# Top-k attention: masks made on scores by key, inside the counting of the next head pair, and five evaluations in place of six

**Trace summary.** How to read it: one execution, slowest core, us unless ns; L and a number is a source line. 1 busy time by engine, 2 the same in 40 slices (tenths; PEclk the granted TensorE clock), 3 DMA queues, 4 the chain that set the end, 5 groups by cost and what they waited for, 6 DMA issues and landing times.

```text
span 11703.6 us, 151199 instructions
## 1 busy us (share of the span) xinstructions
PE 8326.0 (71%) x39528; PEld 3039.3 (26%) x39528; DVE 7408.8 (63%) x12675; ACT 5440.6 (46%) x7132; POOL 3380.1 (29%) x1519
## 2 busy tenths in 40 slices
PE   9889984236988998424698899842369889984236
PEld 3222222133322222213332222221333222222133
DVE  5367756774537775677453777567745377757774
ACT  2335545762233554576223455457622345545762
POOL 4635440000463544000046354400004635440000
PEclk8989996567898999666789899965678889996667
DMA  0000000000000000000000000000000000000000
GB/s 21 11 12 1 1 1 0 0 1 0 15 11 12 1 1 1 0 0 1 0 15 12 11 1 1 1 1 0 1 3 12 13 10 1 1 1 1 0 1 8
DMA packets 20500, 54.21 MB, mean 5 GB/s; under 512 B 6304, under 2 KB 6304, under 8 KB 18592
## 3 DMA queue, kind: packets, MB, share of 16 engines
q1 hardware_dynamic: 10656, 33.14, 0.9%
q10 hardware_dynamic: 9216, 12.60, 0.5%
HBM read 12.16 MB, written 8.39 MB: 2 GB/s over the span
## 4 chain that ended last, share of the span: by engine, by line
PE 61%; DVE 14%; issue 13%; ACT 5%; POOL 3%; DVEq 2%; ACTq 2%; DMA 1%; POOLq 0%; SPq 0%; PEldq 0%
PE PS L322 17%; PE PS L343 9%; PE PS L351 6%; DVE SM L1027 5%; PE PS L592 4%; ACT ARENA L856 3%; PE PS L307 3%; PE PS L583 2%; POOL ARENA L967 2%; PE PS L308 2%; DVE ARENA L1289 2%; PE PS L314 1%; PE PS L315 1%; PE PS L403 1%; PE PS L690 1%
## 5 line engine op out<-in xcount | busy, mean ns | idle before, releaser
L1027 DVE TENSOR_REDUCE SM<-PS 128x1 f32<-128x512 f32 x5120 | 3397.8, 688 | 1564.6 <-PE PS L343 955.5
L715 ACT ACTIVATE ARENA<-PS 128x1024 f32<-128x1024 f32 x2560 | 2615.3, 1023 | 3242.6 <-PE PS L351 1946.1
L991 POOL TENSOR_TENSOR ARENA<-ARENA 128x1024 f32<-128x1024 f32 x896 | 2112.7, 2358 | 2379.1 <-ACT ARENA L715 1837.1
L343 PE MATMUL PS<-ARENA 96*128 96x512 f16 x4096 | 1607.7, 404 | 325.5 <-DVE SM L1027 250.1
L322 PE MATMUL PS<-ARENA 128*32 128x512 f32 (+1 forms) x10240 | 1662.4, 615 | 68.2 <-ACT ARENA L715 61.1
L573 PE MATMUL PS<-K,SM 128*1 128x1 f32 x32 | 3.0, 164 | 2011.2 <-DVE SM L1318 2011.2
L967 POOL TENSOR_TENSOR ARENA<-ARENA 128x1024 f32<-128x1024 f32 x480 | 1128.1, 2350 | 1044.4 <-ACT ARENA L715 1020.7
L1001 POOL COPY ARENA<-X 128x512 f32<-128x512 f32 x32 | 19.4, 613 | 4399.7 <-DVEq L269 4266.7
L351 PE MATMUL PS<-ARENA 98*128 (+1 forms) x4096 | 1242.8, 386 | 7.6 <-DVE ARENA L1042 3.5
L856 ACT ACTIVATE ARENA<-ARENA 128x1024 f16<-128x1024 f32 x864 | 979.3, 1135 | 258.6 <-DVE ARENA L1269 181.4
L343 PEld LDWEIGHTS PS<-ARENA 96*128 (+1 forms) x4096 | 376.1, 97 | 2163.5 <-issue 1786.4
(11 more groups left out here) (258 smaller groups left out, 9897.0 us busy)
## 6 DMA issues: line engine op xcount, KB each, us to landing
ARENA<-XIN SPq DMA_DIRECT2D x192, 64.0 KB, 2.1
ARENA<-XIN ACTq DMA_DIRECT2D x192, 64.0 KB, 2.1
XIN<-x_dram SPq DMA_DIRECT2D x4, 2048.0 KB, 12.9
out_dram<-X SPq DMA_DIRECT2D x4, 2048.0 KB, 8.1
W<-weights_dram SPq DMA_DIRECT2D x1, 2211.5 KB, 8.1
K<-consts_dram SPq DMA_DIRECT2D x1, 1472.0 KB, 11.2
```

What stands on the lines that cost most here:

```text
L343: return mm(PS[:, t % 2, :], QS[h][0:96, bass.ds(col + r * BLK, BLK)], KS[h][0:96, chunk(m)], start=True, stop=True)
L715: go(P[s % 4].rearrange("p (i n) -> p i n", i=2), PS[:, 2 + 2 * (s % 2):4 + 2 * (s % 2), :], ACT.Exp, scale=scale).then_inc(L.p_ready, 1)
L991: nc.gpsimd.tensor_tensor(PSUMS[j % 3], P[2 * j % 4], P[(2 * j + 1) % 4], ALU.add).then_inc(L1.p_summed, 1)
L1027: v.tensor_reduce(MX[:, t // 8, t % 8:t % 8 + 1], PS[:, t % 2, :], AX.X, ALU.max).then_inc(L.tile_free, 1)
```

**Timings so far.**

| what | value |
|---|---|
| time, median of three (lowest to highest) | 11723.59 us (11721.57 to 11728.18) |
| time of the profiled execution | 11705.15 us |
| its span | 11703.6 us |
| PE busy (matmul) | 8326.0 us, 71% |
| DVE busy | 7408.8 us, 63% |
| ACT (ScalarE) busy | 5440.6 us, 46% |
| POOL (GpSimd) busy | 3380.1 us, 29% |
| span of the four head pairs of the first batch (1821.5 to 2632.3 us) | 810.8 us |

**Task.**

```python
q = _l2norm(q)
k = _l2norm(k)
attn = jnp.einsum('bhnd,bhmd->bhnm', q, k) * scale
attn = jnp.clip(attn, -32.0, 32.0)
k_num = max(int(N * K_RATIO), 1)
if k_num < N:
    _, idx = jax.lax.top_k(attn, k_num)
    flat_attn = attn.reshape(-1, N)
    rows = jnp.arange(flat_attn.shape[0])[:, None]
    mask = jnp.zeros(flat_attn.shape, dtype=bool).at[rows, idx.reshape(-1, k_num)].set(True)
    attn = jnp.where(mask.reshape(attn.shape), attn, jnp.float32(-1000000000.0))
attn = jax.nn.softmax(attn, axis=-1)
out = jnp.einsum('bhnm,bhmd->bhnd', attn, v)
```

**Modification.**

- The transposes of masked probabilities go. The threshold of each row, split into two fp16 numbers, is transposed into two more rows of the query operand, and TensorE computes the scores again with keys on the partitions and the threshold already subtracted (`rows_by_key`). ScalarE exponentiates them, which scales each query's row by a factor that the division takes out, and DVE sets to zero what was below the threshold (`cut_off`).
- This is done for pair r - 1 while pair r is counted: three tiles of 16 in each evaluation, the last four behind the evaluations. The last pair's masks come after all pairs.
- Counted are five evaluations in place of six. DVE counts five tiles in the first, and six or seven in the others. The first step takes its slope from the spread of 256 of the 1,024 scores of each row, in place of a constant.
- The heads of pair r + 1 are split while DVE takes the largest eight of pair r. The eight stage barriers within the pairs go (26 stages become 18).
- The sums of the probabilities come from columns of ones in the values' operand, and are spread over the channels by four matmuls (`zsel`).

The core of the diff (removed lines are mostly left out, since the functions of before stand above):

```diff
-        QS2 = [area(64 + 2 * i, 2, FP16) for i in range(2)]
-        KS2 = [area(68 + 2 * i, 2, FP16) for i in range(2)]
-        QKN = area(72, 8)
-        VT2 = area(80, 16).rearrange("p (j h o) -> p j h o", j=8, h=H2)
...
+        KS2 = [[area(72 + 4 * n + 2 * i, 2, FP16) for i in range(2)] for n in range(2)]
+        QKN = area(80, 8)
+        VT2 = area(88, 8).rearrange("p (j h o) -> p j h o", j=8, h=H2)
         LL = area(96, 4)
...
-        EVALS = 7
-        BY_DVE = 7
+        EVALS = 6
         AIM = 4.5
-        BY_ACT = 16 - BY_DVE
-        ACT_PASSES = (EVALS - 1) * BY_ACT + 16 + 16
-        SLOPE = 0.0625 * 2.5066 / N2
+        NEAREST = 3.6
...
+        def by_dve(r, e):
+            return 5 if e == 0 else 6 if r >= 1 and e >= 1 else 7
...
+        FOURS = (0, 4, 8, 12, 15, 16)
+        EXPS = [range(3 * e, 3 * e + 3) for e in range(5)]
+        SAMPLE, TYPICAL = 256, 0.035
+        MARGIN = 2.0 ** -22
+        SLOPE = 2.5066 / N2
...
-        STAGES = 26
+        STAGES = 18
...
+                def select(r):
...
+                def rows_by_key(r):
...
+                        if d < 16:
+                            i, j = d // 8, d % 8
...
+                            if d >= 3:
+                                pe.wait_ge(p2_made, b * 64 + (16 * r + d - 2))
+                            for m in range(2):
+                                last = mm(PS[:, 2 + 2 * (d % 3) + m, :], KS2[r % 2][i][0:98, j * BLK:(j + 1) * BLK],
+                                          QS2[r % 2][i][0:98, chunk(m)], start=True, stop=True)
                             last.then_inc(x2_made, 1)
...
+                        if d % 2 == 1 and d >= 3:
+                            i, j = (d - 2) // 8, (d - 2) % 8
+                            pe.wait_ge(p2_made, b * 64 + (16 * r + d - 1))
+                            for n in range(2):
...
+                                    last = mm(PS[at:at + 32, i, :], VT2[:, j - 1 + n, 2 * r + i, :],
+                                              P2[(d - 3 + n) % 4][:, chunk(m)], start=(j == 1), stop=(j == 7))
                             last.then_inc(pv2_done, 1)
...
+                def cuts(r):
...
+                    pe.wait_ge(cut_split, b * 4 + (r + 1))
+                    for t in range(16):
+                        last = mm(PS[96:98, t // 4, (t % 4) * BLK:(t % 4 + 1) * BLK], CUT[:, t, :], k("ident"),
+                                  start=True, stop=True)
+                    last.then_inc(cut_rows, 1)
...
+                select(0)
+                for r in range(5):
+                    if r < 4:
+                        rows_by_query(r)
+                    if r >= 1:
+                        cuts(r - 1)
+                        rows_by_key(r - 1)
+                    if r < 3:
+                        select(r + 1)
+                    if r < 4:
+                        if r == 3:
+                            pe.wait_ge(p2_made, b * 64 + 48)
+                        pe.wait_ge(bad_summed, b * 4 + (r + 1))
+                        mm(PS[0:1, 3, 0:1], BADSUM, k("mean")[:, 0:1], start=True, stop=True).then_inc(bad_total, 1)
                 stage_end(pe, b, pe_at)
...
+                def signs(t, point, factor):
...
+                    go(JUNK[2 + counts[0] % 2], SROW[:, t, :], ACT.Sign, bias=point[:, t:t + 1], scale=factor,
+                       accum_out=CNT[:, t:t + 1]).then_inc(act_counted, 1)
...
+                def place_cuts(r):
+                    act.wait_ge(cut_rows, b * 4 + (r + 1))
...
+                    for i in range(2):
+                        last = go(QS2[r % 2][i][96:98, :].rearrange("p (m n) -> p m n", m=2), PS[96:98, 2 * i:2 * i + 2, :],
+                                  ACT.Copy)
+                    last.then_inc(cut_placed, 1)
...
+                split_heads(0)
+                for r in range(5):
+                    if r < 4:
+                        if r >= 1:
...
+                    def exps(tiles):
+                        for d in tiles:
+                            act.wait_ge(x2_made, b * 64 + (16 * (r - 1) + d + 1))
...
+                            go(P2[d % 4].rearrange("p (m n) -> p m n", m=2), PS[:, 2 + 2 * (d % 3):4 + 2 * (d % 3), :],
+                               ACT.Exp, scale=float(D2) ** -0.5).then_inc(e2_made, 1)
+
+                    for e in range(EVALS - 1):
+                        if r < 4:
+                            act.wait_ge(mid_ready, b * (4 * EVALS) + (EVALS * r + e + 1))
+                            for t in range(by_dve(r, e), 16):
+                                signs(t, MID, -1.0)
+                        if r >= 1 and e == 0:
+                            place_cuts(r - 1)
+                        if r >= 1:
+                            exps(EXPS[e])
+                    if r >= 1:
+                        exps(range(15, 16))
+                        take_rows(r - 1)
+                    if r < 4:
+                        for g in range(len(FOURS) - 1):
+                            act.wait_ge(four_ready, b * 20 + (5 * r + g + 1))
+                            for t in range(FOURS[g], FOURS[g + 1]):
+                                signs(t, FOUR, -2.0)
+                            if r < 3 and g in (1, 2):
+                                split_heads(r + 1, range(4 * g - 4, 4 * g))
+                assert counts[0] == sum(ACT_PASSES)
...
+                def cut_off(r, tiles):
+                    for d in tiles:
+                        dve.wait_ge(e2_made, b * 64 + (16 * r + d + 1))
+                        e = P2[d % 4].rearrange("p (m n) -> p m n", m=2)
+                        v.scalar_tensor_tensor(e, PS[:, 2 + 2 * (d % 3):4 + 2 * (d % 3), :], 0.0, e,
+                                               ALU.is_ge, ALU.mult).then_inc(p2_made, 1)
+
+                def add_halves(r):
...
+                            last = tt(to, PS[64 + 32 * m:96 + 32 * m, i, :], to, ALU.add)
+                    last.then_inc(o2_taken, 1)
...
+                def count(r, e):
+
+                    n = by_dve(r, e)
+                    for t in range(n):
+                        dve.wait_ge(dve_counted, b * sum(DVE_PASSES) + (counts[0] + 1))
+                        v.tensor_scalar(JUNK[counts[0] % 2], SROW[:, t, :], MID[:, t:t + 1], None, ALU.is_ge, ALU.add,
+                                        accum_out=CNT[:, t:t + 1]).then_inc(dve_counted, 1)
...
+                    if e == 0:
+                        for t in range(16):
+                            if t >= 2:
+                                dve.wait_ge(sampled, b * 64 + (16 * r + t - 1))
+                            v.scalar_tensor_tensor(JUNKS[t % 2], SROW[:, t, 0:SAMPLE], MID[:, t:t + 1], SROW[:, t, 0:SAMPLE],
+                                                   ALU.subtract, ALU.mult, accum_out=RDEV[:, t:t + 1]).then_inc(sampled, 1)
+                        dve.wait_ge(sampled, b * 64 + (16 * r + 16))
+                        dve.sem_inc(wait_passed, 1)
+                    elif r >= 1:
+                        cut_off(r - 1, EXPS[e - 1])
...
+                    v.tensor_scalar(DEV[:, 0:n], CNT[:, 0:n], AIM - KEEP, None, ALU.add)
+                    dve.wait_ge(act_counted, b * sum(ACT_PASSES) + (sum(ACT_PASSES[0:r]) + sum(16 - by_dve(r, i) for i in range(e + 1)) + 2))
+                    v.tensor_scalar(DEV[:, n:16], CNT[:, n:16], -0.5, AIM, ALU.mult, ALU.add)
+                    dve.drain()
...
+                    if e == 0:
+                        v.tensor_scalar(SPAN, POS, 6.0, -3.0, ALU.mult, ALU.add)
+                        v.tensor_scalar(RDEV, RDEV, SLOPE / (2 * TYPICAL * SAMPLE), SLOPE * TYPICAL / 2, ALU.mult, ALU.add)
                         dve.drain()
...
+                        tt(SPAN, SPAN, DEV, ALU.add)
                         dve.drain()
...
+                        tt(SPAN, SPAN, RDEV, ALU.mult)
                         dve.drain()
...
+                        tt(NEXT, SPAN, MID, ALU.add)
...
+                def largest_below(r):
+                    g = 1
+                    for n in range(17):
+                        if n < 16:
+                            if n >= 3:
+                                dve.wait_ge(best_made, b * 64 + (16 * r + n - 2))
+                            v.scalar_tensor_tensor(MK[n % 3], SROW[:, n, :], MID[:, n:n + 1], SROW[:, n, :],
                                                    ALU.is_ge, ALU.subtract, reverse1=True).then_inc(masked, 1)
...
+                        dve.sem_inc(wait_passed, 1)
+                        v.max(BEST[:, t, 0:8], MK[t % 3]).then_inc(best_made, 1)
+                        if t + 1 == FOURS[g]:
...
+                            dve.wait_ge(best_made, b * 64 + (16 * r + t + 1))
                             dve.sem_inc(wait_passed, 1)
...
+                            tt(FOUR[:, a:t + 1], BEST[:, a:t + 1, 3], BEST[:, a:t + 1, 4], ALU.add).then_inc(four_ready, 1)
+                        if t == 7 and r >= 1:
+                            add_halves(r - 1)
```

(101 more changed lines are left out.)

266 lines of the change are left out of this document (116 added, 150 removed).

**Effect.** Change in run time: -6.6%.

| | before | after |
|---|---|---|
| median of 4 runs, us | 11723.07 (11721.57 to 11728.18) | 10949.98 (10946.54 to 10954.38) |
| ratio, with 95% interval | 1 | 0.934 [0.9324, 0.9356] |

The account below looks back on a forecast made before the run. Each phase of a pair was taken as bound by another engine, with ScalarE pacing the new evaluations. A batch sums to 670 us against 808, four batches save about 550: 11,175 us, 8 times in 10 between 11,070 and 11,320.

Parts of the forecast that it names:

- The overlap: In a pair's evaluations: ten signs on ScalarE take 11.3 us, three exponentials fit in about 3 us between; 14.8 us each.
- scores 18: Term of the middle pair's sum: computing the pair's scores takes 18 us.
- Five evaluations: Term of the middle pair's sum: 19.5 us for the first, with sampled spread, plus 4 x 14.8 with masks.
- the threshold 11: Term of the middle pair's sum: the threshold phase takes 11 us.
- the last four masks 6: Term of the middle pair's sum: the last four masks take 6 us.
- the largest eight 49: Term of the middle pair's sum: finding the largest eight, with the next heads' split and additions, takes 49 us.
- a middle pair: Second and third head pair of a batch: 163 us against 202.
- The first pair: First head pair of a batch, without masks but with its own split: 153 us.
- the last one: Last head pair of a batch, with no further split: 157 us.
- The masks left over: After the last pair of a batch: its remaining masks take 30 us.
- the spreading of the sums: After the last pair's masks in each batch: spreading the sums takes 4 us.
- The risk: In the search: five evaluations leave a row outside the window; bisection costs 530 us and more, two such pairs near 12,310.

**Why the prediction was right in its direction and too small in its size.**

**The main cause of the 773 us is that the masks stopped being a phase.** Exponentials, masks and values took 49.6 us of each head pair, with PE busy for 48.2. Now twelve of a pair's sixteen tiles lie in the evaluations (the countings) of the next pair, and 4.75 us are left behind them. For the twelve pairs of that kind this is 12 x 44.9 = 538 us, and for the four last pairs of a batch (36.2 us in place of 49.6) another 54. Runs show which part of it is overlap: with all sixteen masks of a pair put into one stretch, the kernel took 11,189 us, 239 us more. There the sixteen masks took 25.0 us, about 7 of them a wait of ScalarE while DVE made other counts first. So the other part, 25 to 32 us a pair, belongs to their new form, scores computed by key without transposes and copies. That part is worked out from windows; no run put the transposes back alone.

Of the other parts, one evaluation fewer is worth 210 us (a run with six took 11,160), letting TensorE run four score tiles ahead of the copies in place of two is worth 132 us (with two it took 11,082), and the hidden split of the heads 35 us (as a phase of its own, 10,985). The masks' overlap, the evaluation and the four tiles, undone together, cost 600 us, against 581 one by one, so they add up. Part of this gain is paid back: five evaluations now take 75.5 us where five of before would take 65.7 (5 / 6 of 78.8), for the sample and because ScalarE signs ten tiles in place of nine, so that DVE has time to mask; and DVE's phase of the largest eight holds the next split.

**The overlap: right.** The prediction said that ScalarE sets the pace of an evaluation with ten signs at 1.13 us, that about 3 us of small DVE steps stand between them, and that three exponentials fit there: 14.8 us. Measured were 14.1 to 14.6 us in the pair read here, and up to 15.4 in the others. The trace shows the three exponentials from 2188.66 to 2191.59 us and the next sign at 2191.52, just after DVE has moved the middle (2191.41). The gaps were not quite free: without masks, and with nine signs, an evaluation of the first pair takes 13.05 us. The Trainium skill's page "Perfetto Trace Analysis" says, in its section "Optimization Strategy", that a kernel whose most contended engine changes over time may gain from interleaving those regimes. This kernel agrees: with the masks in one stretch it took 239 us more.

**The step that failed: terms of the sum were too large, above all "scores 18".** The term is the time in which TensorE makes a pair's 16 score tiles and ScalarE and DVE copy them. Measured were 11.1 us in the pair read here, and 9.9 to 12.2 us in the four pairs of the batch, 11.3 us on average. 6.7 us in each of sixteen pairs are 107 of the 225 us that the forecast missed. The prediction gave no reason for the 18 us, which kept the phase near the 20.1 us of before. What had bound it was that TensorE could be only two tiles ahead of the copies: with that alone put back, two matmuls and one copy took turns at 2.36 us for two tiles, the granted clock stayed at 0.50, and the phase was 19.3 us. The change lets TensorE be four tiles ahead, by another wait and bank index, and the prediction does not speak of it. With four, 32 matmuls pass in 10.91 us, 0.34 us apart on average; the clock rises from 0.50 to 0.98 on the way, and from then on the copies bind, DVE's 1.15 us apart. How much of the gain is the clock's no run shows.

A matmul's duration in the trace is not its distance from the next. A single one took 0.63 us at a granted clock of 0.50 (1.2 GHz), yet at that clock the weight loads of successive matmuls began 0.43 us apart. The Trainium skill's page "TensorE: Matmul & The Clock Gate" gives, in "Single matmul latency", (219 + N) / 1.2 ns at the lower clock for a bf16 matmul with 128 rows, 609 ns for 512 columns; its section "Back-to-back issue gap" gives N / 1.2, 427 ns. The trace, of fp16 matmuls with 96 rows, comes close to both.

The other terms were off by less, nearly all on the same side, so the sum had no luck in errors that cancel. Five evaluations were forecast at 78.7 us a pair and took 75.5; the threshold 11 and took 8.55; the last four masks 6, and took 4.75; the largest eight 49, and took 48.0. That makes a middle pair 148.2 us in place of 163. The first pair was forecast at 153 us and took 144.8, the last one 157 and took 143.5. The masks left over went the other way, 36.2 us where 30 was forecast; the spreading of the sums, forecast at 4, took 2.1 us behind them (2446.6 us to the first reciprocal at 2448.7). Over four batches these are 8 x 14.8 + 4 x 8.2 + 4 x 13.5 - 4 x 6.2 + 4 x 1.9 = 188 us, the scores among them. Another 26 us come from the stage of before, which was taken as 808 us a batch and is 814.6 on average up to the same reciprocal. These 214 us are nearly all of the 225.

**The risk: real, but it did not come about.** The strongest way to a slower kernel was that five evaluations leave a row outside the window and a pair is bisected. No bisection pass is in the trace after. But with the old constant in place of the sampled spread, two of the sixteen pairs were bisected, and the kernel took 12,153 us, slower than before the change. One such search took 612 us, where the forecast said 530 and more. So on these inputs the step to five evaluations is safe with the sample and not with the old constant. The sample costs about 21 us, which is that run without its two bisections (10,929 us) set against the kernel after. A constant closer to the spread of these inputs was not run, so it is not shown that a sample is needed.

**What stays open.** 773 - (239 + 210 + 132 + 35) = 157 us are the form by key, less what it and the sample give back, and the stage barriers that went. No run tells these apart, and none parts the clock from the four tiles.

**What to carry to other kernels.**

Where two engines work in turn at each step of a search, the time that one spends on the other's step is room for a job of another item, here the masks of the previous pair: fill it in portions that fit the gap, since the same work in one stretch cost 20.3 us more for each pair. Before sizing a phase, read how far the producer may run ahead of the consumer before and after; two tiles ahead, matmuls and copies took turns, four tiles ahead the phase took 11.1 us in place of 19.3. And where a shorter search is backed by a slow fallback, find out how near the fallback is: the old constant in place of the sampled spread here turned a gain of 6.6% into a loss of 3.7%.

**What the runs showed of the hardware that was not expected.**

- The granted clock of the same 32 score matmuls differed with what TensorE did. It was 0.50 where PE could be only two tiles ahead and waited for each copy, and 0.81 with four tiles ahead: 0.50 at first, behind 16.6 us in which PE stood idle, and 0.98 further on, after PE had been busy without a break. Where 14 fp32 matmuls had run for 7.65 us and ended 1.4 us before them, they passed in 8.69 us, in a window at 0.93.
- Passes with a sum begin closer together than they last. Signs of 128 x 1,024 last 1.14 us with a read of the sum of 0.19 us behind each, and begin every 1.13 us; DVE's counts last 1.28 us and begin every 1.20 us. Costing them by duration alone, or by duration plus read, is too much.
- Signs and exponentials alternate on ScalarE in every evaluation that has masks, and yet the exponential's line has only four table loads (1,283 ns each) among its 256 passes, one for each batch, and the sign's line has none.
- DVE's mask with one operand from PSUM took 1,218 ns, the masking pass of the same size ahead of the largest eight, with both operands in SBUF, 1,274 ns. So the read from PSUM did not make it slower.
